# Layer norm in two halves of the tokens, with f32 sums and rstd by exp and log

**Trace summary.** How to read it: one execution, slowest core, us unless ns; L and a number is a source line. 1 busy time by engine, 2 the same in 40 slices (tenths; PEclk the granted TensorE clock), 3 DMA queues, 4 the chain that set the end, 5 groups by cost and what they waited for, 6 DMA issues and landing times. The chain is left out here.

```text
span 4789.8 us, 54830 instructions; the slowest of 8 cores (4773.0 to 4789.8 us)
## 1 busy us (share of the span) xinstructions
PE 4228.9 (88%) x21392; PEld 1982.6 (41%) x21809; DVE 1507.2 (31%) x1676; ACT 875.2 (18%) x932; POOL 277.5 (6%) x177
## 2 busy tenths in 40 slices
PE   1399999999999999970888871999999999999998
PEld 0134444444444444430434430344444444444444
DVE  3522222222222222236433357122222222222222
ACT  1001111111111111120433340111111111111111
POOL 0200000000000000002212222000000000000000
PEclk8699999999999999995777765999999999999999
DMA  3412222222222222102344403122222222223221
GB/s 85 72 24 43 43 43 43 43 44 40 41 41 40 41 40 41 23 3 40 49 71 71 71 1 58 33 41 55 42 41 43 40 40 40 40 41 56 41 40 73
DMA packets 99668, 212.78 MB, mean 44 GB/s; under 512 B 5413, under 2 KB 5413, under 8 KB 97618
## 3 DMA queue, kind: packets, MB, share of 16 engines
q0 software_dynamic: 85472, 173.36, 23.2%
q1 hardware_dynamic: 13944, 35.89, 2.5%
HBM read 369.54 MB, written 8.57 MB: 79 GB/s over the span
## 5 line engine op out<-in xcount | busy, mean ns | idle before, releaser
L582 PE MATMUL ff_pA<-zT,ff_w 128*128 128x512 bf16 (+1 forms) x4512 | 951.7, 362 | 15.0 <-DMA ff_w<-sW 9.9
L606 PE MATMUL ff_pA<-ff_g,ff_w 128*128 128x512 bf16 (+1 forms) x4513 | 950.4, 362 | 6.1 <-issue 1.5
L582 PE MATMUL ff_pB<-zT,ff_w 128*128 128x512 bf16 (+1 forms) x4520 | 949.0, 361 | 4.6
L606 PE MATMUL ff_pB<-ff_g,ff_w 128*128 128x512 bf16 (+1 forms) x4518 | 948.4, 361 | 4.7
L660 DVE TENSOR_TENSOR ff_g<-ff_r,ff_c 128x1024 bf16<-128x1024 bf16 (+1 forms) x480 | 340.3, 709 | 1415.8 <-ACT ff_r L645 1415.8
L645 ACT ACTIVATE ff_r<-ff_pA,eb1c 128x1024 bf16<-128x1024 f32 (+1 forms) x240 | 273.7, 1140 | 2303.5 <-PE ff_pA L582 2303.5
L582 PEld LDWEIGHTS ff_pA<-zT,ff_w 128*128 128x128 bf16 x4608 | 430.1, 98 | 496.6 <-issue 16.9
L606 PEld LDWEIGHTS ff_pA<-ff_g,ff_w 128*128 128x128 bf16 x4608 | 429.7, 98 | 488.3 <-issue 10.3
L582 PEld LDWEIGHTS ff_pB<-zT,ff_w 128*128 128x128 bf16 x4608 | 429.5, 98 | 483.2
L606 PEld LDWEIGHTS ff_pB<-ff_g,ff_w 128*128 128x128 bf16 x4608 | 428.1, 98 | 486.3 <-issue 6.2
L669 DVE TENSOR_TENSOR R<-ff_pA,R 128x1024 f32<-128x1024 f32 (+1 forms) x256 | 322.0, 1258 | 617.7 <-PE ff_pA L606 509.0
(11 more groups left out here) (116 smaller groups left out, 1719.1 us busy)
## 6 DMA issues: line engine op xcount, KB each, us to landing
ff_w<-eW POOLq DMA_DIRECT2D x60, 2048.0 KB, 17.1
ff_c<-scr_cwt SPq DMA_DIRECT2D x45, 256.0 KB, 3.4
ff_w<-sW POOLq DMA_DIRECT2D x4, 2048.0 KB, 24.1
at_wA<-WkT POOLq DMA_DIRECT2D x4, 2048.0 KB, 16.9
at_wB<-WvT POOLq DMA_DIRECT2D x4, 2048.0 KB, 17.0
at_wA<-WqT POOLq DMA_DIRECT2D x4, 2048.0 KB, 16.7
at_wB<-WoT POOLq DMA_DIRECT2D x4, 2048.0 KB, 16.1
outT<-R SPq DMA_DIRECT2D x2, 4096.0 KB
```

Source lines behind the costliest of these rows:

```text
L582: mm = t.matmul(bank[:, to:to + tn], wb[m1 % 3][:, c, dh * P:(dh + 1) * P], zT[:, c, cl0 + ho + to: cl0 + ho + to + tn], start=(c == 0), s ...
L606: mm = t.matmul(bank[:, to:to + tn], wb[m2 % 3][:, dh, do * P:(do + 1) * P], gbuf[:, dh, to:to + tn], start=(dh == 0), stop=last)
```

**Timings so far.**

| | before |
|---|---|
| device time, lowest of its runs | 4785.88 us |
| profiled execution, its own time | 4791.35 us |
| profiled execution, span of the slowest core | 4789.8 us |
| TensorE busy | 4228.9 us (88%) |
| VectorE busy | 1507.2 us (31%) |
| ScalarE busy | 875.2 us (18%) |
| GpSimd busy | 277.5 us (6%) |
| first layer norm, from its first cast to its last addition | 47.35 to 183.02 us |
| third layer norm, the same | 2839.34 to 2957.30 us |
| mean granted clock of TensorE, slowest core | 0.927 |

**Computes.**

```python
def _layernorm(x, axis=-1, eps=1e-5):
    m = jnp.mean(x, axis=axis, keepdims=True)
    v = jnp.var(x, axis=axis, keepdims=True)
    return (x - m) / jnp.sqrt(v + eps)

# x: (1, 16384, 1024)
x = x + 0.5 * _L0_ffn_ref(_layernorm(x, axis=-1), ...)   # router, top 3 of 15 experts, one shared expert
x = x + _L0_attn_ref(_layernorm(x, axis=-1), ...)        # 16 heads, a band of 32 keys to either side
x = x + 0.5 * _L0_ffn_ref(_layernorm(x, axis=-1), ...)   # the same weights as the first
```

**Modification.** The mean is summed from `R` itself in f32, with weights of -1/D, so the cast falls away; the squares are summed with weights of 1/D, so the two scalings of the rows fall away. Each half of the tokens now has its own chain: evacuate, row arithmetic, broadcast, normalise. The root and the reciprocal become exp(-0.5 log(v + eps)) on ScalarE. The normalisation is (x - mean), written to `zT` in bf16, and then times rstd, by VectorE for 5 chunks and by GpSimd for 3. Each tile of 512 tokens has PSUM banks of its own for both sums. The mean is broadcast by one trip through HBM and rstd by another, one after the other, for each half.

```diff
--- before.py
+++ after.py
@@ -109,9 +109,11 @@
         identf = es.enter_context(nc.sbuf_tensor("identf", [P, P], F32))
         identb = es.enter_context(nc.sbuf_tensor("identb", [P, P], BF16))
         ones_col = es.enter_context(nc.sbuf_tensor("ones_col", [P, 1], BF16))
+        ncol = es.enter_context(nc.sbuf_tensor("ncol", [P, 1], F32))
+        qcol = es.enter_context(nc.sbuf_tensor("qcol", [P, 1], BF16))
         iota15 = es.enter_context(nc.sbuf_tensor("iota15", [P, NE], F32))
         cwf = es.enter_context(nc.sbuf_tensor("cwf", [P, NCH, NE], F32))
-        cst = es.enter_context(nc.sbuf_tensor("cst", [P, 3], F32))
+        cst = es.enter_context(nc.sbuf_tensor("cst", [P, 4], F32))
         onesr = es.enter_context(nc.sbuf_tensor("onesr", [1, TX], BF16))
         cwx = es.enter_context(nc.sbuf_tensor("cwx", [16, TX], BF16))
 
@@ -160,6 +162,9 @@
                     g.iota(ioB[:, :], [[0, P]], channel_multiplier=1,
                            allow_small_or_imprecise_dtypes=True)
                     g.memset(ones_col[:, :], 1.0)
+                    g.memset(ncol[:, :], -1.0 / D)
+                    g.memset(qcol[:, :], 1.0 / D)
+                    g.memset(cst[:, 3:4], -0.5)
                     g.memset(onesr[:1, :], 1.0)
                     g.memset(cst[:, 0:1], EPS)
                     g.memset(cst[:, 1:2], 0.5)
@@ -203,126 +208,164 @@
         def phase_ln(cl0, cln):
             uid[0] += 1
             u = uid[0]
-            sl = slice(cl0, cl0 + cln)
             hw_w = cln // 2
+            NDV = 5
             with ExitStack() as ps:
                 ssum = ps.enter_context(nc.sbuf_tensor(f"ln_su{u}", [1, TX], F32))
                 ssq = ps.enter_context(nc.sbuf_tensor(f"ln_sq{u}", [1, TX], F32))
+                svar = ps.enter_context(nc.sbuf_tensor(f"ln_va{u}", [1, TX], F32))
+                slog = ps.enter_context(nc.sbuf_tensor(f"ln_lg{u}", [1, TX], F32))
                 srstd = ps.enter_context(nc.sbuf_tensor(f"ln_sr{u}", [1, TX], F32))
-                sc0r = ps.enter_context(nc.sbuf_tensor(f"ln_sc{u}", [1, TX], F32))
-                rbB = ps.enter_context(nc.sbuf_tensor(f"ln_rb{u}", [P, TX], F32))
-                c0B = ps.enter_context(nc.sbuf_tensor(f"ln_c0{u}", [P, TX], F32))
-                gsq = ps.enter_context(nc.sbuf_tensor(f"ln_gsq{u}", [P, DC, TX // 2], BF16))
-                psA = ps.enter_context(nc.psum_tensor(f"ln_psA{u}", [1, 512], F32))
-                psB = ps.enter_context(nc.psum_tensor(f"ln_psB{u}", [1, 512], F32))
-                act0, pe0, dve0 = s_act.n, s_pe.n, s_dve.n
-                hw1 = s_hw.n
+                mB = ps.enter_context(nc.sbuf_tensor(f"ln_mb{u}", [P, TX], F32))
+                rB = ps.enter_context(nc.sbuf_tensor(f"ln_rb{u}", [P, TX], F32))
+                gsq = ps.enter_context(nc.sbuf_tensor(f"ln_gsq{u}", [P, DC, cln // 2], BF16))
                 tl = tiles(hw_w, 512)
                 nt = len(tl)
-                dve1 = dve0 + 2 + 4 * nt
-                act1 = act0 + 2
-                NGC = 2
+                psA = [ps.enter_context(nc.psum_tensor(f"ln_psA{u}_{i}", [1, 512], F32))
+                       for i in range(nt)]
+                psB = [ps.enter_context(nc.psum_tensor(f"ln_psB{u}_{i}", [1, 512], F32))
+                       for i in range(nt)]
+                act0, pe0, dve0 = s_act.n, s_pe.n, s_dve.n
+                hw0n = s_hw.n
                 with nc.Block() as blk:
                     @blk.scalar
                     def _(s):
                         for hw in range(2):
+                            c0 = cl0 + hw * hw_w
                             if hw == 1:
-                                s.wait_ge(s_pe.h, pe0 + nt)
-                            c0 = cl0 + hw * hw_w
+                                s.wait_ge(s_pe.h, pe0 + 2 * nt)
                             for c in range(DC):
-                                mm = s.activation(gsq[:, c, 0:hw_w], R[:, c, c0:c0 + hw_w], AF.Square)
+                                mm = s.activation(gsq[:, c, 0:hw_w],
+                                                  R[:, c, c0:c0 + hw_w], AF.Square)
                                 if c == DC - 1:
                                     mm.then_inc(s_act.h, 1)
-                        s.wait_ge(s_dve.h, dve1 + 1)
-                        s.activation(srstd[:, 0:cln], ssq[:, 0:cln], AF.Sqrt,
-                                     bias=cst[0:1, 0:1]).then_inc(s_act.h, 1)
-                    s_act.n += 3
+                        for hw in range(2):
+                            o0 = hw * hw_w
+                            s.wait_ge(s_dve.h, dve0 + 3 * (hw + 1))
+                            s.activation(slog[:1, o0:o0 + hw_w], svar[:1, o0:o0 + hw_w],
+                                         AF.Ln, bias=cst[0:1, 0:1])
+                            s.drain()
+                            s.activation(srstd[:1, o0:o0 + hw_w], slog[:1, o0:o0 + hw_w],
+                                         AF.Exp, scale=cst[0:1, 3:4]).then_inc(s_act.h, 1)
+                    s_act.n += 4
 
                     @blk.tensor
                     def _(t):
-                        gt = 0
                         for hw in range(2):
-                            t.wait_ge(s_act.h, act0 + hw + 1)
-                            t.wait_ge(s_dve.h, dve0 + hw + 1)
                             c0 = cl0 + hw * hw_w
+                            o0 = hw * hw_w
                             for ti, (to, tn) in enumerate(tl):
-                                if gt >= 1:
-                                    t.wait_ge(s_dve.h, dve0 + 2 + 2 * gt)
+                                if hw == 1 and ti == 0:
+                                    t.wait_ge(s_dve.h, dve0 + 1)
                                 for c in range(DC):
                                     st, sp = (c == 0), (c == DC - 1)
-                                    t.matmul(psA[0:1, 0:tn], ones_col[:, :],
-                                             zT[:, c, c0 + to: c0 + to + tn], start=st, stop=sp)
-                                    mm = t.matmul(psB[0:1, 0:tn], ones_col[:, :],
-                                                  gsq[:, c, to:to + tn], start=st, stop=sp)
+                                    mm = t.matmul(psA[ti][0:1, 0:tn], ncol[:, :],
+                                                  R[:, c, c0 + to: c0 + to + tn],
+                                                  start=st, stop=sp)
                                     if sp:
                                         mm.then_inc(s_pe.h, 1)
-                                gt += 1
-                    s_pe.n += 2 * nt
+                            t.wait_ge(s_act.h, act0 + hw + 1)
+                            for ti, (to, tn) in enumerate(tl):
+                                if hw == 1 and ti == 0:
+                                    t.wait_ge(s_dve.h, dve0 + 2)
+                                for c in range(DC):
+                                    st, sp = (c == 0), (c == DC - 1)
+                                    mm = t.matmul(psB[ti][0:1, 0:tn], qcol[:, :],
+                                                  gsq[:, c, to:to + tn],
+                                                  start=st, stop=sp)
+                                    if sp:
+                                        mm.then_inc(s_pe.h, 1)
+                    s_pe.n += 4 * nt
 
                     @blk.vector
                     def _(v):
+                        def evacs(hw, sq, ptensors, dst):
+                            o0 = hw * hw_w
+                            base = pe0 + (2 * hw + sq) * nt
+                            for ti, (to, tn) in enumerate(tl):
+                                v.wait_ge(s_pe.h, base + ti + 1)
+                                v.tensor_copy(dst[:1, o0 + to:o0 + to + tn],
+                                              ptensors[ti][0:1, 0:tn])
+                            v.drain()
+                            v.nop().then_inc(s_dve.h, 1)
+
+                        def rowmath(hw):
+                            o0 = hw * hw_w
+                            rs = slice(o0, o0 + hw_w)
+                            v.tensor_tensor(out=svar[:1, rs], in0=ssum[:1, rs],
+                                            in1=ssum[:1, rs], op=ALU.mult)
+                            v.drain()
+                            v.tensor_tensor(out=svar[:1, rs], in0=ssq[:1, rs],
+                                            in1=svar[:1, rs], op=ALU.subtract)
+                            v.drain()
+                            v.nop().then_inc(s_dve.h, 1)
+
+                        def npass(hw, p2):
+                            c0 = cl0 + hw * hw_w
+                            o0 = hw * hw_w
+                            v.wait_ge(s_hw.h, hw0n + 32 * (2 * hw + p2 + 1))
+                            for c in range(NDV):
+                                sl = slice(c0, c0 + hw_w)
+                                if p2:
```

(115 more changed lines are left out.)

**Estimate beforehand.** The prediction took the three layer norms, about 390 us, to lie fully on the path with nothing beside them. Savings of 60 us twice and some 45 us, about 160 us from 4786 us, gave 4630 us, range 4580 to 4705.

**Effect.** The edit saved 3.1% of the run time.

| | before | after |
|---|---|---|
| lowest of the executions | 4785.88 us | 4624.89 us |
| median of all executions | 4916.76 us (10) | 4854.51 us (13) |
| profiled execution: span of the slowest core | 4789.8 us | 4623.4 us |
| first layer norm, from ScalarE's table load to the last operation on `zT` | 47.31 to 183.02: 135.7 us | 47.02 to 124.70: 77.7 us |
| second layer norm | 2120.99 to 2254.56: 133.6 us | 2061.20 to 2137.68: 76.5 us |

The kernel is faster: the ratio of comparable executions is 0.9686, with an interval of 0.9634 to 0.9739. The medians stand so much higher than the lowest times, with both kernels, because in many executions the four cores of one die ran at a lower granted clock, and the ratio and the times given for the experiments leave those out.

What follows compares the result with a forecast made beforehand.

Steps and rivals of the forecast that it cites:

- About 160 us from 4786 us: Whole kernel: 60 us saved in each of the first two layer norms and some 45 us in the third.
- I predict 4630 us, range 4580 to 4705: Whole kernel's time after the change; faster by over 2% given 0.86, within 2% 0.11, slower 0.03.
- Each stage lies fully on the path: Three layer norms: nothing runs beside them, as TensorE's next work needs the whole zT; about 390 us in all.
- 76 us in place of 136: First layer norm, counted the same for the second: the chained new steps shorten the stage by 60 us.
- Some 45 us in the third: Third layer norm, counted as 118 us before the change: saving of some 45 us.
- At four passes 0.86 us: TensorE's f32 sums over R: 0.86 us per 512 columns against bf16's 0.21 us, so 15 us a half in place of 4.
- About 40 us in place of 27: GpSimd's normalising work with 3 of 8 chunks in place of 2, at 6.3 us for a whole-width operation.
- last passes bound by GpSimd to about 119: End of the first layer norm: GpSimd bounds the last passes to about 119 us, VectorE to 123.
- The way to the other side: Layer norms: f32 sums of 60 us a half make each stage 25 us longer, kernel 4860 us; slower given 0.03.

**Why the prediction was right in the change's gain and wrong in the time.**

**The main cause.** The layer norm now starts normalising after 24.5 us in place of 89.1 us, as only the sums, the row arithmetic and the mean's broadcast of the first half stand ahead of it. Three parts make this up, by runs that take them out one after the other: with all statistics again ahead of all passes the kernel took 4690 us in place of 4625 us (65 us for the overlap); with root and reciprocal back as well, 4732 us (42 us for the reciprocal); and the 56 us from there to 4788 us are the shorter serial chain: a first broadcast waited for 5.91 us in place of 15.50 us (in the first stage), two scalings of a row gone, half-width row arithmetic, and PSUM banks per tile, so that TensorE needn't wait for an evacuation. How these last 56 us split was read from the traces and was not measured by runs of their own. The 42 us hold for this order of taking out: the reciprocal put back into the whole new kernel cost 46 to 52 us, and taken out of the kernel before it gave 33 us.

**"About 160 us from 4786 us": right.** The comparable executions went from 4786 to 4625 us, 161 us, at a ratio of 0.9686 where 4630/4786 is 0.9674; the spans differ by 166.4 us. In part this is luck: the first two stages gave 2.0 and 2.9 us less than the 60 us forecast for each and the third gave 5.5 us more than its 45 us, and the terms of 60, 60 and 45 us had been rounded to 160 us.

**"I predict 4630 us, range 4580 to 4705": wrong for the time as it was measured.** The median of all 13 executions is 4854.51 us. The failed step is the base: the sum started from 4786 us, the lowest time, as if that were what an execution usually shows, though the two times given with the profile were 4785.88 and 5179.10 us. The median of the ten executions of the kernel before is 4916.76 us, so the medians differ by 62 us and not by 160 us, and even from that base the forecast gain gives only 4757 us. The other part of the error is that the sum had no term for a die at a lower granted clock: eight of the 13 executions had one at 0.79 to 0.92, where the other die had 0.95, and took 4762 to 5445 us. In the same eight the cores of the other die took 4609 to 4627 us, so the new layer norms kept their gain there. Whether the change makes such executions more frequent, 13 and 10 executions cannot tell.

**"Each stage lies fully on the path": right.** The stages became 58.0, 57.1 and 50.5 us shorter, 165.7 us of 166.4 us.

**"76 us in place of 136": right.** The first stage took 77.7 us in place of 135.7 us. Inside it, the sums and squares of half 0 were ready at 68.5 us (forecast 68), the mean landed at 71.3 us (73), VectorE ended its first pass at 84.4 us (85), and the last one at 124.7 us (123). A trip through HBM took 5.0 to 6.7 us (forecast 5 to 6).

**"Some 45 us in the third": too low.** It was 50.5 us. The stage before was counted as 118 us, from 2839.34 us, which the table of the kernel before gives as its first cast too. That row lies inside the casts; the first one starts at 2835.72 us, and the stage took 121.6 us.

```profile
2835.72 4.91 DVE L267 CAST zT<-R 128x1024 bf16<-128x1024 f32 x8 [0.46 <-PEq L1054]
```

**"At four passes 0.86 us": right in size.** The f32 sum of a half takes 14.79 us where the bf16 sum of its squares takes 3.85 us. The Trainium skill, page "FP8 and Floating Point Precision", section "TensorE Precision Notes", says that true FP32 takes four passes through the array; the ratio of 3.8 here, latency included, agrees. What the prediction did not draw from its own price is that this part is a loss: with cast and bf16 sums put back the kernel took 4615 us, 10 us less, as VectorE has nothing else to do while the cast runs.

**"About 40 us in place of 27" for GpSimd, and "last passes bound by GpSimd to about 119": half right.** GpSimd worked 37.0 us and ended at 112.5 us, and the last pass ran on VectorE alone, 6.10 us for five chunks. The contention was counted, and it is real: one VectorE multiplication takes 3.25 to 3.56 us beside GpSimd and 1.28 us without. But its consequence was not drawn, that GpSimd's three chunks are a loss as a whole. With all eight chunks on VectorE the kernel took 4610 us, 15 us less. What the third chunk alone costs against the two of the kernel before was not measured.

**The way to the other side, much costlier f32 matmuls or the low clock all through, did not come.** Half the pace showed only at the start of a stage. In the first one the granted clock reads 1.00 from 47.0 us to 71.5 us, but the first 4.8 us of the sum run at half the later pace, and that sum took 17.06 us in place of 14.79 us. In the second stage, which TensorE enters after 2.1 us without a matmul, the granted clock reads 0.50, the level of 1.2 GHz, from 2063 to 2064 us and 1.00, the level of 2.4 GHz, again from 2066 to 2087 us, and in the third 1.00 from 2717 to 2735 us.

**What to carry to other kernels.**

Where a serial statistic stands between a reduction and a pass over the data, cut the data in two and send the first statistic on as soon as it is known: the rest of the chain then runs under the pass, and the engine that makes the pass becomes the limit. At that point every operation on that engine costs its full time, so move row arithmetic such as a reciprocal off it, and check that a second engine that is to help it does not take turns with it. A part of a kernel that wins on the whole can still lose by itself; the f32 sums and GpSimd's chunks did here, and only runs that take out one part at a time showed it. Both taken out at once was not run. And a forecast has to say which time its base is: the lowest and the median of one kernel lay 131 us apart here, almost as much as the whole gain.

**What the runs showed of the hardware.**

- Tensor-tensor operations of VectorE and GpSimd with both inputs in SBUF hardly overlap. A bf16 multiplication over 128x1088 takes 1.28 us on VectorE when GpSimd is quiet and 2.25 us on GpSimd while VectorE evacuates PSUM; when both multiply, VectorE's takes 3.25 to 3.56 us and GpSimd's mostly 3.18 to 3.30 us; 32 operations on VectorE alone (38.8 us) were faster than 20 beside 12 on GpSimd (43.6 us).
- An operation on a single partition pays the same: the row arithmetic over 1x1088 took 1.28 us alone and 2.44 and 3.18 us beside GpSimd in the first stage.
- VectorE's reciprocal of a row of 2176 on one partition takes 13.74 us, where a multiplication of two such rows takes 2.41 us and an exponential on ScalarE 2.11 us.
- The broadcast of one row of 1024 or 1088 f32 values through HBM to 128 partitions, with its write ahead of it, took 5.0 to 6.7 us in the kernel after. In the kernel before VectorE waited 15.50 and 13.76 us for two rows of 2176, and 10.06 us for two of 2048.
